# Value weights in four quarters, the value groups in two parts, and the first roots on ScalarE

## The edit

ku and vu load in four transfers of 256 columns. A group of values is made in two parts of 256 columns: the first quarter of all four token tiles, a weight transpose, the second quarter; then the third, a weight transpose, and the fourth. The high part of a quarter of vu's weights is one copy, of VectorE for the first and fourth, of ScalarE for the second and third. The seventh group (from 0) moves from bank 0 to bank 2. The roots of x's normalisation are ScalarE's Sqrt with VectorE's reciprocal, in place of GpSimd's power. ScalarE loads the table of Sqrt at the start and that of Tanh between two value copies.

```diff
-        VALUE_BANK = [0, 2, 3, 6, 1, 0, 3, 0, 7, 0, 4, 5, 1, 7, 6, 0]
+        VALUE_BANK = [0, 2, 3, 6, 1, 0, 3, 2, 7, 0, 4, 5, 1, 7, 6, 0]
...
+        VU_LOADED = ["w_vu", "w_vu_second", "w_vu_third", "w_vu_right"]
+        WU_HIGH = [("wu_hi_v", 1), ("wu_hi_made", 1), ("wu_hi_made", 2), ("wu_hi_v", 2)]
...
-            sp.dma_start(pair[:, :, columns(0)], pair_in[:, :, columns(0)]).then_inc(s["w_vu"], 16)
-            sp.dma_start(pair[:, :, columns(1)], pair_in[:, :, columns(1)]).then_inc(s["w_vu_right"], 16)
+            for q, landed in enumerate(VU_LOADED):
+                sp.dma_start(pair[:, :, quarter_columns(q)], pair_in[:, :, quarter_columns(q)]).then_inc(s[landed], 16)
...
-            for lo, hi in HALVES:
-                inverse_root(lo, hi)
...
+            def quarter_high(k, q):
+                before = [n for n in range(k) if VALUE_BANK[n] == VALUE_BANK[k]]
+                if before and q == 2:
+                    wait_values(before[-1])
+                if value_bank(k) in XT_BANK:
+                    pe.wait_ge(s["xt_moved"], XT_BANK.index(value_bank(k)) + 1)
+                t, _ = value_place(k)
+                pe.wait_ge(s["xhi_made"], t // HALF_TILES + 1)
+                pe.wait_ge(s[WU_HIGH[q][0]], WU_HIGH[q][1])
+                mm(value_bank(k)[:, quarter_columns(q % 2)], xn_hi[:, tile(t)], wu_hi[:, quarter_columns(q)], start=True, stop=False)
...
-                pe.wait_ge(s["w_" + order[m] if m else "w_vu_right" if half else "w_vu"], 16)
+                pe.wait_ge(s["w_" + order[m] if m else "w_vu_right" if half else "w_vu_second"], 16)
...
+            for t in range(NT):
+                quarter_high(t, 0)
+            for lo, hi in HALVES:
+                for t in range(lo, hi):
+                    quarter_tokens_low(t, 0)
+                for t in range(lo, hi):
+                    quarter_weights_low(t, 0)
             turn_weights(0)
-            for k in range(4):
-                value_high(k)
-            value_rest(0)
-            value_rest(1)
+            for t in range(NT):
+                quarter_high(t, 1)
+            for t in range(NT):
+                quarter_tokens_low(t, 1)
+                quarter_weights_low(t, 1)
+            for k in (4, 5, 7, 6):
+                quarter_high(k, 2)
+            for k in (4, 5, 7, 6):
+                quarter_tokens_low(k, 2)
+            for k in (4, 5, 7, 6):
+                quarter_weights_low(k, 2)
             turn_weights(1)
-            value_rest(2)
-            value_rest(3)
-            for k in range(4, 7):
-                value_group(k)
+            for k in range(4, 8):
+                quarter_high(k, 3)
+                quarter_tokens_low(k, 3)
+                quarter_weights_low(k, 3)
             turn_weights(2)
             turn_weights(3)
-            value_group(7)
...
+            load_root()
+            first_root(0)
+            first_root(1)
             turned_high(0)
-            value_weights_high(0)
             turned_high(1)
+            value_weights_high(1)
             turned_whole(0)
             turned_whole(1)
-            value_weights_high(1)
             move_weights(0)
-            for k in range(0, 8, 2):
-                move_values(k)
+            move_values(0)
+            value_weights_high(2)
+            move_values(2)
+            a(root_loaded[:, :], eps[:, :], ACT.Tanh)
+            move_values(4)
+            move_values(6)
...
+            row_sums(x_tile, *HALVES[0])
+            row_moments(*HALVES[0])
+            row_sums(x_tile, *HALVES[1])
+            row_moments(*HALVES[1])
+            normalise_x(0)
+            normalise_x(1)
...
             value_weights_high(0)
             turned_low(0)
             value_weights_low(0)
             turned_low(1)
-            value_weights_high(1)
             value_weights_low(1)
             move_values(1)
+            value_weights_low(2)
+            move_values(3)
+            value_weights_high(3)
+            value_weights_low(3)
             move_weights(1)
-            move_values(3)
             move_values(5)
+            move_values(7)
             move_weights(3)
-            move_values(7)
```

More of the change, by code:

```diff
@@ L283, in columns, with quarter_columns @@
             return slice(half * 512, half * 512 + 512)
+        def quarter_columns(q):
+            return slice(q * 256, q * 256 + 256)
         def value_bank(k):
@@ L295, in castle_moe @@
             logits_made logits_shifted gates_exped route_step cw_ready
-            cwt_made cwt_moved bias_made bias_moved hid_made hid_ready ye_made ye_added ye_weighed shared_added shared_joined ffn_normed ffn_centred result_ready tile_ready last_ye last_root last_rstd eps_made""".split()
-        s = {n: ctx.enter_context(nc.semaphore(n)) for n in names + ["w_vu_right"] + ["w_" + n for n in QKVS]}
+            cwt_made cwt_moved bias_made bias_moved hid_made hid_ready ye_made ye_added ye_weighed shared_added shared_joined ffn_normed ffn_centred result_ready tile_ready last_ye last_root last_rstd first_root first_rstd eps_made""".split()
+        s = {n: ctx.enter_context(nc.semaphore(n)) for n in names + ["w_vu_second", "w_vu_third", "w_vu_right"] + ["w_" + n for n in QKVS]}
         def p_blocks(dst, src, u, slots):
@@ L546, in value_group @@
                 c = columns(half)
-                if k < 8:
-                    value_high(k)
[L549 to L558, removed]
+                mm3(value_bank(k)[:, :], xn_hi[:, tile(t)], xn_lo[:, tile(t)], wv_hi[:, c], wv_lo[:, c])\
+                    .then_inc(s["val_made"], 1)
@@ L559, in value_high @@
+            def quarter_high(k, q):
+                before = [n for n in range(k) if VALUE_BANK[n] == VALUE_BANK[k]]
+                if before and q == 2:
+                    wait_values(before[-1])
                 if value_bank(k) in XT_BANK:
                     pe.wait_ge(s["xt_moved"], XT_BANK.index(value_bank(k)) + 1)
-                pe.wait_ge(s["wu_hi_made"], half + 1)
-                pe.wait_ge(s["wu_hi_v"], half + 1)
-                mm(value_bank(k)[:, :], xn_hi[:, tile(t)], wu_hi[:, columns(half)], start=True, stop=False)
@@ L565, in value_rest @@
-            def value_rest(k):
-                t, half = value_place(k)
-                c = columns(half)
-                pe.wait_ge(s["xlo_made"], t // HALF_TILES + 1)
-                mm(value_bank(k)[:, :], xn_lo[:, tile(t)], wu_hi[:, c], start=False, stop=False)
-                pe.wait_ge(s["wu_lo_made"], half + 1)
-                mm(value_bank(k)[:, :], xn_hi[:, tile(t)], wu_lo[:, c], start=False, stop=True).then_inc(s["val_made"], 1)
+                t, _ = value_place(k)
+                pe.wait_ge(s["xhi_made"], t // HALF_TILES + 1)
@@ new lines, in quarter_high, with quarter_tokens_low, quarter_weights_low @@
+                pe.wait_ge(s[WU_HIGH[q][0]], WU_HIGH[q][1])
+                mm(value_bank(k)[:, quarter_columns(q % 2)], xn_hi[:, tile(t)], wu_hi[:, quarter_columns(q)], start=True, stop=False)
+            def quarter_tokens_low(k, q):
+                t, _ = value_place(k)
+                pe.wait_ge(s["xlo_made"], t // HALF_TILES + 1)
+                mm(value_bank(k)[:, quarter_columns(q % 2)], xn_lo[:, tile(t)], wu_hi[:, quarter_columns(q)], start=False, stop=False)
+            def quarter_weights_low(k, q):
+                t, _ = value_place(k)
+                pe.wait_ge(s["wu_lo_made"], q + 1)
+                last = mm(value_bank(k)[:, quarter_columns(q % 2)], xn_hi[:, tile(t)], wu_lo[:, quarter_columns(q)], start=False, stop=True)
+                if q % 2:
+                    last.then_inc(s["val_made"], 1)
@@ L878, in _ @@
             warm(KEEP_WARM[2])
-            turn_weights(0)
-            for k in range(4):
-                value_high(k)
-            value_rest(0)
-            value_rest(1)
+            for t in range(NT):
[5 more added lines that the diff above has]
+                    quarter_weights_low(t, 0)
+            turn_weights(0)
+            for t in range(NT):
[9 more added lines that the diff above has]
+                quarter_weights_low(k, 2)
             turn_weights(1)
-            value_rest(2)
-            value_rest(3)
-            for k in range(4, 7):
-                value_group(k)
+            for k in range(4, 8):
+                quarter_high(k, 3)
+                quarter_tokens_low(k, 3)
+                quarter_weights_low(k, 3)
             turn_weights(2)
             turn_weights(3)
-            value_group(7)
             turn_weights(4)
@@ L1125, in product_high, with value_weights_high @@
                   scale=1.0 if k >= 4 else SCALE).then_inc(s["prod_hi"], 1)
-            def value_weights_high(half):
-                act.wait_ge(s["w_vu_right" if half else "w_vu"], 16)
-                c = slice(half * 512, half * 512 + 256)
+            def value_weights_high(q):
+                act.wait_ge(s[VU_LOADED[q]], 16)
+                c = quarter_columns(q)
```

(36 more changed lines are left out.)

## The program it belongs to

```python
qkvs = (x @ w_qkv).reshape(B, S, 6, HEADS, DIM_HEAD)      # x is layernormed first
qkvs = jnp.transpose(qkvs, (2, 0, 3, 1, 4))
qu, ku, vu, qc, kc, vc = (qkvs[t] for t in range(6))
...
quku = jnp.einsum('bhid,bhjd->bhij', qu, ku)              # qu scaled
la = jnp.where(causal, 0.0, jax.nn.sigmoid(quku))
su = jnp.einsum('bhmtc,bhtcd->bhmtd', la_b, vu_b)
scores = qk.reshape(b, h, s, nb, BLOCK_N) - jax.nn.silu(su)
p = jax.nn.softmax(scores.reshape(b, h, s, s), axis=-1)
o = jnp.einsum('bhij,bhjd->bhid', p, v)
...
x = x + _layernorm(_L0_attn_ref(_layernorm(x, axis=-1), w_qkv, w_out), axis=-1)
x = x + _layernorm(_L0_ffn_ref(_layernorm(x, axis=-1), ...), axis=-1)   # 15 experts, top 3, and a shared one
```

## Where the time went without the edit

| | |
|---|---|
| median of 3 runs | 128.3 us (128.3 to 128.54) |
| the profiled execution's own time | 128.68 us |
| its span, slowest core | 127.0 us (cores: 125.7 to 127.0) |
| TensorE busy | 119.8 us, 94% |
| VectorE, ScalarE, GpSimd busy | 93.8, 88.6, 49.2 us |
| chain that ended last | PE 89%, DMA 6%, DVE 2% |
| granted TensorE clock, mean of the slowest core | 0.99 |

### Profiler output for the unedited kernel

The page is one execution under the profiler, slowest core; times in us unless marked ns, Lnnn a source line. Parts: engine busy times, 40 slices in busy tenths (PEclk is TensorE's granted clock), DMA queues, the critical chain, the costliest instruction groups (busy, mean ns, idle before and its releaser), DMA issues.

```text
span 127.0 us, 2658 instructions; the slowest of 8 cores (125.7 to 127.0 us)
## 1 busy us (share of the span) xinstructions
PE 119.8 (94%) x909; PEld 113.9 (90%) x909; DVE 93.8 (74%) x317; ACT 88.6 (70%) x236; POOL 49.2 (39%) x84
## 2 busy tenths in 40 slices
PE   6879999999999999999999999999999999999950
PEld 6768899988989999999999989999999999999940
DVE  0658567576896989586887899898773687964993
ACT  4047555687689899889895886867957865798510
POOL 7210000070245547374747475526600274249200
PEclk9999999999999999999999999999999999999995
DMA  3899994190000000000000000000000000001001
GB/s 90 161 257 307 346 298 116 34 304 3 8 3 0 0 0 5 0 0 0 0 5 3 0 0 3 0 5 3 0 0 0 5 0 0 0 0 49 0 0 41
DMA packets 7773, 6.49 MB, mean 51 GB/s; under 512 B 560, under 2 KB 6736, under 8 KB 7760
## 3 DMA queue, kind: packets, MB, share of 16 engines
q1 hardware_dynamic: 7616, 6.26, 18.0%
q10 hardware_dynamic: 144, 0.07, 0.2%
HBM read 6.06 MB, written 0.26 MB: 50 GB/s over the span
## 4 chain that ended last, share of the span: by engine, by line
PE 89%; DMA 6%; DVE 2%; issue 1%; SPq 0%; DVEq 0%
PE bank L528 15%; PE bank L530 15%; PE bank L529 15%; PE bank L808 10%; PE bank L645 7%; DMA work<-in_w_qkv 6%; PE bank L614 6%; PE bank L857 4%; PE bank L841 4%; PE bank L661 2%; PE bank L563 2%; PE bank L571 1%; PE bank L574 1%; PE bank L602 1%; PE bank L624 1%; DVE late L1475 1%
## 5 line engine op out<-in xcount | busy, mean ns | idle before, releaser
L989 ACT ACTIVATE work<-work,neg_max 128x512 f32<-128x512 f32 (+3 forms) x32 | 17.7, 556 | 8.0 <-DVE neg_max L1302 7.9
L441 POOL TENSOR_SCALAR work<-work,row_inv 128x512 f32<-128x512 f32 (+3 forms) x32 | 16.9, 532 | 16.5 <-DVE row_inv L1310 15.6
L1063 ACT ACTIVATE vu<-bank,b 128x256 f32<-128x256 f32 x32 | 14.1, 475 | 4.9 <-PE bank L530 4.8
L808 PE MATMUL bank<-w,vu 128*128 128x128 f32 x116 | 16.4, 276 | 0.0
L1302 DVE CUSTOM_DVE_ANT_0 work<-bank,work 128x512 f32<-128x512 f32 (+3 forms) x32 | 14.9, 482 | 1.9 <-POOL work L429 1.5
L808 PEld LDWEIGHTS bank<-w,vu 128*128 128x128 f32 x116 | 14.7, 191 | 0.1
L1475 DVE SCALAR_TENSOR_TENSOR late<-bank,qu_t,late 128x128 f32<-128x128 f32 x40 | 11.6, 344 | 3.1 <-PE bank L808 2.9
L1246 DVE TENSOR_TENSOR p_lo<-bank,p_hi 128x384 fp32r<-128x384 f32 (+2 forms) x26 | 12.2, 491 | 1.1 <-ACT p_hi L1001 1.0
L645 PE MATMUL bank<-ident,work 128*128 128x128 f32 x80 | 11.8, 275 | 0.0
L423 POOL TENSOR_TENSOR rstd<-var_eps,half_power 128x2 f32<-128x2 f32 x7 | 4.9, 703 | 16.1 <-DVE var_eps L1220 15.9
L1001 ACT ACTIVATE p_hi<-bank 128x384 fp32r<-128x384 f32 (+2 forms) x26 | 10.8, 456 | 0.5 <-PE bank L645 0.3
(11 more groups left out here) (177 smaller groups left out, 372.2 us busy)
## 6 DMA issues: line engine op xcount, KB each, us to landing
work<-in_w_qkv SPq DMA_DIRECT2D x2, 512.0 KB, 7.7
w<-in_w_qkv SPq DMA_DIRECT2D x2, 512.0 KB, 11.4
late<-in_eW SPq DMA_DIRECT2D x1, 960.0 KB
w<-in_eW SPq DMA_DIRECT2D x1, 960.0 KB
vp_mid<-in_w_qkv SPq DMA_DIRECT2D x1, 512.0 KB, 9.0
vp_last<-in_w_qkv SPq DMA_DIRECT2D x1, 512.0 KB, 10.6
late<-in_w_out SPq DMA_DIRECT2D x1, 512.0 KB, 13.7
x_in<-in_x SPq DMA_DIRECT2D x1, 256.0 KB, 3.5
```

What stands on the lines that cost most here:

```text
L441: g.tensor_scalar(probs(u, c), probs(u, c), row_inv[:, c:c + 1], 1.0, ALU.mult, ALU.mult).then_inc(s["row_normed"], 1)
L808: last = mm(YE_BANK[k % len(YE_BANK)][:, tile(t)], hidden[:, e, tile(t)], w2[:, e, :], start=True, stop=True)
L989: a(probs(u, c), probs(u, c), ACT.Exp, bias=neg_max[:, c:c + 1], scale=-1.0, accum_out=row_sum[:, c:c + 1]).then_inc(s["row_exped"], 1)
L1063: a(hidden[:, e, 0:w], HID_BANK[k % len(HID_BANK)][:, 0:w], ACT.Relu, bias=b1[:, e:e + 1]).then_inc(s["hid_ready"], 1)
```

## Timing with the edit

Run time stayed within half a per cent, up by 0.34%.

The kernel takes 128.88 us after the change (median of 14 runs) against 128.53 us before (median of 14 runs): 1.0034 times the time before, 95% interval 1.0023 to 1.0046. It is slower by 0.35 us. The prediction was faster, 127.8 us. The time is that of the slowest of eight cores. Three of the 14 runs before took about 144 us and are left out of the ratio, and of two experiments further down (on a chip whose cores 0 to 3 ran at a lower clock) only cores 4 to 7 are compared, in the executions in which these ran at full clock.

The account below looks back on a forecast made before the run. The prediction took TensorE's chain, waiting for the first half of ku and vu at 8.55 us, as the bound. 1.1 us ahead, less 0.2 for shorter matmuls and 0.4 at the third quarter, gave 0.5 won: 127.8 us, range 127.2 to 128.4.

Parts of the forecast that it names:

- What the weights' landing bounded: Start of value stage: TensorE waited for the first half of ku and vu, landed at 8.55 us, 7.3 us after issue.
- the sum: Net gain forecast for the whole kernel: 1.1 - 0.2 - 0.4 = 0.5 us won.
- When a quarter of the weights lands: Loading of ku and vu: half of a 512 KB transfer lands between 6.4 and about 7.5 us.
- 1.1 us ahead after the first quarter: TensorE: first weight transpose ends at about 9.55 instead of 9.25 us, with 1.4 us of values done.
- 0.4 us lost at the third quarter: ScalarE's copy of the third quarter's high part is ready near 11.4 us, TensorE at about 11.0: 0.4 us lost.
- 0.2 us for shorter matmuls: TensorE's value groups: twenty-four more, shorter matmuls cost 2 x 0.12 - 0.23 us each, 0.2 us in all.
- Roots on ScalarE 0.2 to 0.4 us quicker: x's normalisation: two short ScalarE roots plus reciprocals replace GpSimd's shared 1.51 us root, perhaps 0.2 to 0.4 us earlier.
- Tanh's table load is free: On ScalarE between value copies: the 1.28 us load falls where ScalarE waits for groups.
- Time won ahead of 16 us reaches the end: TensorE is 89% of the whole chain, so time won before the products should reach the kernel's end.
- The strongest other way: Value stage: quarters with 1 KB rows land late and third-quarter copies come far behind; stalls eat all gain, 128.5 us.

Follow-up runs that it names:

- two experiments further down: Changed kernel with weights in two transfers: mean span 127.23 us; kernel before with four transfers, change's roots and tables, whole groups: 126.87; kernel before 126.20.

## Afterwards

### Why the prediction was wrong

The forecast was that a quarter of the weights lets the value groups start earlier, 0.5 us net, from 128.3 to 127.8 us. The kernel became 0.35 us slower (128.88 against 128.53, ratio 1.0034, 1.0023 to 1.0046). The main cause: the new order makes TensorE stand still ahead of the third quarter (the third 256 columns of the value weights). ScalarE's copy of the third quarter's high part stands behind a weight copy and a value copy, and TensorE is idle for it, 0.38 to 0.40 us on each of the eight cores; close behind this wait lies a second one, for the PSUM banks that the third quarter needs. Together 0.7 us are lost there. With nothing changed but that copy put first on ScalarE, and the second weight transpose put into TensorE's gap, the kernel took 128.41 us beside 128.87 for the change and 128.47 for the kernel before, all on one chip. So the loss against the kernel before is gone when this idle time is, with the transfers, the quarters and the roots left as the change has them. (On another chip, without the changed kernel beside it, the reordered one took 128.76 us against 128.65 for the kernel before, 1.0012, 0.9995 to 1.0028.)

Step by step:

- **What the weights' landing bounded.** The prediction took 8.55 us as the moment for which TensorE waits. That was the slowest core of one execution. There the stage's first matmul was issued at 8.60 us; on the other seven it was at 7.44 to 7.96 us, and the mean of all eight was 7.83. After the change it was 7.41. So the start brought 0.4 us, and only one core could gain the microsecond that the sum was built on. This is the step that failed first.
- **When a quarter of the weights lands.** The prediction put it between 6.4 and 7.5 us. The first 256 KB transfer landed 3.6 to 4.6 us after its issue at 1.28, so at 4.9 to 5.9 us. The quarter was never waited for: the first value matmul came when the tokens were ready.
- **1.1 us ahead after the first quarter.** The prediction had the first weight transpose end at 9.55 us with 1.4 us of value work done, against 9.25 without. On core 2, the one that it read, it ended at 9.92 (9.48 + 0.44): 0.75 us ahead. On core 4, where the weights were in time in both kernels, it ended at 8.26 before (7.82 + 0.44) and at 9.90 after. 9.90 less the 1.42 us of value work is 8.48: TensorE was 0.2 us behind, not 1.1 ahead. The first quarter's twelve matmuls took 1.78 us (7.52 to 9.30 in the timeline) instead of 12 x 0.118 = 1.42, as the second pair of them waits for ScalarE's copy of the second pair of token tiles. The prediction expected them to be held up by VectorE's low parts and allowed 0.1 us for it; this wait it did not name. It is the second step that failed.
- **0.4 us lost at the third quarter.** The wait for ScalarE's copy was right in mechanism and size: 0.38 to 0.40 us of idle time. But 1.16 us passed where 0.47 was needed, so 0.7 was lost, and this is the third step that failed. The other 0.3 us is in the four matmuls themselves, which took 0.78 us where they take 0.47 without a stop. Elsewhere a standstill alone added 0.2: in the kernel before, the first weight transpose took 0.66 us behind its wait and the next one 0.44. The part of the banks is small here: ScalarE had emptied the last matmul's bank at 12.04 us, and it was issued at 12.14, 0.12 behind the one before. The banks become the bound when the copy comes sooner: with the copy alone put first the idle time went, but the four matmuls took 0.86 us, each of the last three waiting for its bank, and the products started only 0.2 us earlier.
- **The sum, on the core that it was made for.** 0.75 ahead less 0.14 (next point) less 0.7 is nothing won, and on core 2 the first weight product came at 16.88 us against 16.89. On the other seven cores the start was worth less, and they lost 0.5 to 1.2 us.
- **0.2 us for shorter matmuls.** Right: 48 matmuls at 0.118 against 24 at 0.23 us is 5.66 against 5.52, 0.14 us.
- **Roots on ScalarE 0.2 to 0.4 us quicker.** Near in size (from the start of the statistics to the last normalised tile 2.69 us instead of 3.14, 0.45 quicker), with one condition that the prediction did not name. Alone, with halves and whole groups, they changed nothing (1.0001, 0.9986 to 1.0017). With the quarters kept and the roots back on GpSimd the kernel took 129.42 us, 0.77 over the kernel before instead of 0.35 to 0.4: only with quarters are the tokens what comes last.
- **Tanh's table load is free.** Right: it ran from 12.06 to 13.34 us on ScalarE, whose next value copy had to wait for TensorE until 14.25 us anyway.
- **Time won ahead of 16 us reaches the end.** Right, and time lost does too: from the first weight product to the end of the span every core took 110.0 to 110.2 us, before and after the change.
- **The strongest other way** named late quarters and stalls at the third quarter's copies that eat all of the gain, 128.5 us. Its second half is the outcome, and more: the kernel became slower, which had a chance of 0.11. Late quarters are real but were not what cost here. With whole groups and four transfers the kernel took 129.1 us against 128.47 (1.0051, 1.0034 to 1.0069), with TensorE waiting up to 1.2 us for the last quarter; the change uses that quarter late enough.

Why the reordered kernel only draws level: its 0.4 us earlier start is spent on 0.14 us of shorter matmuls and 0.36 us of waits in the first quarter (1.78 against 1.42 us), and on some cores on the transpose's wait for the last quarter of the weights (0.16 and 0.33 us on two of eight). The two moves were timed together beside the changed kernel, so how much each of them brings there is not shown. What remains open is whether an order exists that keeps the first quarter free of waits too; none was tried.

### What to carry to other kernels

In a kernel on eight cores, look at the cores' spans before pricing a wait: a DMA wait on the slowest core's page may be one core's late landing, and what it costs there is no measure for the other seven. Here the slowest core's span was 127.0 us and the next one's 126.3, so that wait was worth at most 0.7 us of that execution's time. Splitting work so that it can start earlier pays only if the engines that feed each piece deliver in the new order. Write down, for every piece, when its operand copy and its bank are ready behind everything ahead of them in the feeding engine's program, and put independent work (here a 0.44 us weight transpose) in front of the piece that comes up short.

### What the runs showed of the hardware that was not expected

The landing of early transfers scatters a great deal over the cores of one execution. In the kernel before, the first 512 KB of weights landed 5.3 to 7.3 us after its issue, and x (256 KB, issued first) 2.7 to 3.5 us. In one execution of a reordered kernel x took 4.2 us on one core, and that core's products came last (16.93 us against 16.11 to 16.50 on the others).

The same 1 MB of weights in four transfers of 1 KB rows had landed at 9.4 to 11.3 us by core (10.2 in the mean), in two transfers of 2 KB rows at 9.4 to 10.1 us (9.8). The last of the four was issued 1 us later (2.8 against 1.8 us). These are one execution each; in the profile of the kernel with the roots alone moved, two transfers landed as late as 10.9 us on one core, so the ranges overlap. The Trainium skill, "DMA: Bandwidth & Descriptors", on why a DMA increments its semaphore by 16, says that a transfer is spread over up to 16 engines that finish independently, and only the full count means that it has landed. No run here shows which of the engines was late, or why the four take longer.

ScalarE's switch of tables (from that of Sqrt to that of Tanh), in the timeline of the changed kernel on core 4:

```profile
12.06 1.28 ACT L1184 ACT_TABLE_LOAD   x1
...
13.35 0.20 ACT L1184 ACTIVATE root_loaded<-eps 128x1 f32<-128x1 f32 x1
...
14.25 1.30 ACT L970 ACTIVATE vu<-bank 128x512 f32<-128x512 f32 x2 [0.70 <-PE bank L577]
```

The load took 1.28 us, the value copy before it had ended at 12.04, and the Tanh behind it started at 13.35 us, right at the load's end. The Trainium skill, "ScalarE: Activation LUTs", on what ACT_TABLE_LOAD costs, gives about 1.28 us for the load, which this trace bears out, and a drain of about 1.38 us on top for every switch. This trace shows no such drain: by that figure the switch would take 2.66 us, and 1.29 passed.
